# Attention scores as three 64-row products per head, two heads side by side on the array's rows

**Trace summary.** How to read it: one execution, slowest core, us unless ns; L and a number is a source line. 1 busy time by engine, 2 the same in 40 slices (tenths; PEclk the granted TensorE clock), 3 DMA queues, 4 the chain that set the end, 5 groups by cost and what they waited for, 6 DMA issues and landing times.

```text
span 310.5 us, 4121 instructions; the slowest of 8 cores (306.2 to 310.5 us)
## 1 busy us (share of the span) xinstructions
PE 254.0 (82%) x1284; PEld 192.3 (62%) x1284; DVE 232.5 (75%) x387; ACT 198.1 (64%) x421; POOL 168.4 (54%) x184
## 2 busy tenths in 40 slices
PE   8599779999889999899899677679947678544595
PEld 8488658777678787698687466468833235332142
DVE  1755566867666869988988996846863999997993
ACT  1565697998986789979979846440485589720000
POOL 2573345227545437776374497732683697825900
PEclk9899999999979999999999979989875998955879
DMA  6972432632542213644625435103930000000003
GB/s 165 307 201 92 126 104 78 169 101 70 143 131 68 68 34 103 183 157 121 186 77 167 130 76 182 50 0 108 298 138 0 0 0 0 1 2 0 0 0 135
DMA packets 15349, 30.82 MB, mean 99 GB/s; under 512 B 1888, under 2 KB 2016, under 8 KB 14816
## 3 DMA queue, kind: packets, MB, share of 16 engines
q1 hardware_dynamic: 15328, 30.56, 33.2%
HBM read 27.41 MB, written 1.05 MB: 92 GB/s over the span
## 4 chain that ended last, share of the span: by engine, by line
PE 51%; DVE 22%; issue 11%; ACT 8%; DMA 4%; POOL 3%; SPq 0%; DVEq 0%; POOLq 0%; ACTq 0%
PE banks L956 9%; PE banks L1034 7%; PE banks L948 7%; PE banks L1015 6%; PE banks L1133 4%; PE banks L1026 3%; DVE conv L880 3%; PE banks L1005 3%; PE banks L1027 3%; PE banks L1006 3%; DVE chunk_max L889 3%; DVE hidden L873 2%; DMA x_sb<-in_x 2%; ACT probs L558 2%; PE banks L975 2%
## 5 line engine op out<-in xcount | busy, mean ns | idle before, releaser
L434 POOL TENSOR_SCALAR probs<-probs,inv_sum 128x512 f32<-128x512 f32 x64 | 43.6, 694 | 69.4 <-DVE inv_sum L749 69.3
L558 ACT ACTIVATE probs<-banks,neg_max 128x512 f32<-128x512 f32 x64 | 43.6, 688 | 14.6 <-DVE neg_max L744 14.2
L754 DVE TENSOR_TENSOR ptL<-banks,ptH 128x512 fp32r<-128x512 f32 x64 | 41.2, 682 | 9.0 <-ACT ptH L566 8.9
L744 DVE TENSOR_REDUCE neg_max<-banks 128x2 f32<-128x1024 f32 x32 | 38.9, 1217 | 3.2 <-PE banks L1006 2.9
L1015 PE MATMUL banks<-consts,probs 128*128 128x128 f32 x256 | 37.3, 287 | 4.8 <-DVE ptL L754 4.1
L1015 PEld LDWEIGHTS banks<-consts,probs 128*128 128x128 f32 x256 | 30.8, 147 | 12.2 <-POOL probs L434 5.7
L1026 PE MATMUL banks<-ptH,vHL 128*128 128x512 f32 x64 | 26.8, 418 | 12.7 <-issue 7.6
L566 ACT CAST ptH<-banks 128x512 fp32r<-128x512 f32 x64 | 34.7, 593 | 2.7 <-PE banks L1015 2.3
L1005 PE MATMUL banks<-kHH,qHL 128*128 128x512 f32 x64 | 27.7, 432 | 0.1
L1027 PE MATMUL banks<-ptL,vHL 128*128 128x512 f32 x64 | 25.9, 405 | 0.0
L1006 PE MATMUL banks<-kL,qHL 128*128 128x512 f32 x64 | 25.6, 401 | 0.0
(11 more groups left out here) (129 smaller groups left out, 616.4 us busy)
## 6 DMA issues: line engine op xcount, KB each, us to landing
prep<-in_w SPq DMA_DIRECT2D x48, 256.0 KB, 3.4
act_out<-in_w SPq DMA_DIRECT2D x4, 1024.0 KB, 11.9
stage<-in_wk SPq DMA_DIRECT2D x8, 256.0 KB, 2.8
stage<-in_wq SPq DMA_DIRECT2D x8, 256.0 KB, 3.3
stage<-in_wv SPq DMA_DIRECT2D x8, 256.0 KB, 3.5
kHH<-kHH SPq DMA_DIRECT2D x16, 128.0 KB, 2.4
stage<-in_wo SPq DMA_DIRECT2D x8, 256.0 KB, 4.1
x_sb<-in_x SPq DMA_DIRECT2D x2, 512.0 KB, 5.8
```

Of the source, the lines that this page charges most:

```text
L434: pool.tensor_scalar(tile, tile, inv_sum[:, u % 2, q:q + 1], 1.0, ALU.mult, ALU.mult).then_inc(probs_done, 1)
L558: act.activation(probs[:, u % 2, q], scores[:, u % 2, q], ACT.Exp, bias=neg_max[:, u % 2, q:q + 1], accum_out=row_sum[:, u % 2, q:q + 1]). ...
L744: dve.tensor_reduce(neg_max[:, u % 2], scores[:, u % 2], AX_X, ALU.max, negate=True).then_inc(max_done, 1)
L754: dve.tensor_tensor(pt_tile(ptL, u, q), turned[:, q], pt_tile(ptH, u, q).bitcast(F32), ALU.subtract).then_inc(pt_low, 1)
```

**Timings so far.**

- time: 311.38 us
- profiled execution: 312.25 us; span of the slowest core 310.5 us
- TensorE matmuls: 254.0 us busy (82%), 1284
- VectorE: 232.5 us (75%), 387
- ScalarE: 198.1 us (64%), 421
- GpSimd: 168.4 us (54%), 184
- chain that ended last: TensorE 51%, VectorE 22%, issue 11%, ScalarE 8%, DMA 4%

**Task.**

```python
# x, ctx: (8, 512, 512) f32;  16 heads of 64
q = (layernorm(x) @ Wq.T + bq);  k = ctx @ Wk.T + bk;  v = ctx @ Wv.T + bv
scores = einsum('bhqd,bhkd->bhqk', q, k) / 8
attn = softmax(scores, axis=-1)
x = x + tanh(g_xattn) * (einsum('bhqk,bhkd->bhqd', attn, v) as (b, s, 1024)) @ Wo.T
# then a gated feed-forward block: layernorm, quantise, w1 (512 -> 2048, weights rounded to
# -1/0/1), depthwise conv over 3 tokens, silu, quantise, w2 (2048 -> 512)
```

**Patch.** A unit becomes a quarter of a pair of heads by another order: unit u is head u % 2 of the pair u // 4, query half (u % 4) // 2. `score(i)` makes units 2i and 2i + 1 together, for both heads of the pair: Q and K stand as qH, qL, kH, kL with head 0 on partitions 0 to 63 and head 1 on 64 to 127, and each product is a matmul of 64 rows per head, the two heads in turn. All four score banks are written by one `score`, which waits for the exponentials of both units before. The high and the low part of a Q or K projection are one 128-row instruction each; the DMA copies of K and the zero padding are gone. The turned probabilities have buffers for two heads, the two heads of a pair are weighed in the first two units of the next pair, and the last two at the end. The order tables of the engines and the places of the tasks are new.

```diff
-LATER_TASKS = sorted([(1, 0, "V", 1)] + [(4 * p, 1, "K", p + 1) for p in range(NP - 1)] + [(4 * p + 2, 1, "Q", p + 1) for p in range(NP - 1)]
-                     + [(4 * p + 3, 1, "V", p + 2) for p in range(NP - 2)])
+LATER_TASKS = sorted([(1, 0, "V", 1)] + [(4 * p, 1, "K", p + 1) for p in range(NP - 1)] + [(4 * p + 1, 1, "Q", p + 1) for p in range(NP - 1)]
+                     + [(4 * p + 2 + (p == 0), 1, "V", p + 2) for p in range(NP - 2)])
...
-W1_TOTAL_AT = 13
+W1_TOTAL_AT = 14
...
 PE_ORDER = [
-    ("turn", "score", "task"),
-    ("score", "weigh", "turn"),
-    ("score", "task0", "turn", "task1"),
-    ("weigh", "turn", "score", "task"),
+    ("turn", "task", "weigh"),
+    ("score", "turn", "task", "weigh"),
+    ("turn", "task"),
+    ("score", "turn", "task"),
 ]
 ACT_ORDER = [
-    ("turned", "task", "exp", "split", "sum"),
-    ("upper", "turned", "exp", "split", "sum"),
-    ("turned", "task", "split", "sum", "exp"),
-    ("upper", "turned", "task", "exp", "split", "sum"),
+    ("turned", "exp", "task", "split", "sum"),
+    ("upper", "exp", "turned", "task", "split", "sum"),
+    ("exp", "turned", "upper", "task", "split", "sum"),
+    ("turned", "exp", "task", "split", "sum"),
 ]
 DVE_ORDER = [
     ("max", "turned", "task", "clip"),
-    ("max", "turned", "context", "clip"),
-    ("turned", "max", "task", "clip"),
-    ("max", "turned", "task", "context", "clip"),
-]
...
+    ("context", "max", "turned", "task", "clip"),
+    ("max", "turned", "context", "task", "clip"),
+    ("max", "turned", "task", "clip"),
 ]
...
+def weighed_at(u):
+
+    return 2 * (u // 4) - 2 + u % 4 if u >= 4 and u % 4 < 2 else None
+
+
+def evicted_at(u):
+
+    return weighed_at(u - 1) if u > 4 else None
...
-            qHL, kHH, kL = sb("qHL", [P, 2, 2, S], F32R, attention), sb("kHH", [P, 2, 2, S], F32R, attention), sb("kL", [P, 2, 2, S], F32R, attention)
+            qH, qL, kH, kL = (sb(n, [P, 2, S], F32R, attention) for n in ("qH", "qL", "kH", "kL"))
...
-            ptH, ptL = sb("ptH", [P, TC, S], F32R, attention), sb("ptL", [P, TC, S], F32R, attention)
+            ptH, ptL = sb("ptH", [P, TC, 2, S], F32R, attention), sb("ptL", [P, TC, 2, S], F32R, attention)
...
-            t = 2 * (u % 2) + q
-            return pt[:, :, t * P:(t + 1) * P]
+            t = 2 * (u % 4 // 2) + q
+            return pt[:, :, u % 2, t * P:(t + 1) * P]
...
-            wait(eng, scores_done, 4 * (which - 1))
+            wait(eng, scores_done, 2 * (which - 1))
...
-                    dst, bias = (qHL, bq8) if kind == "Q" else (kHH, bk_sb)
-                    a = which % 2
-                    ins = act.activation(dst[0:64, a, 0], acc[0:64], ACT.Identity, bias=bias[0:64, which:which + 1])
-                    if (kind, which) == ("Q", 0):
-                        ins.then_inc(head0_high, 1)
-                    act.activation(dst[64:128, a, 1], acc[64:128], ACT.Identity, bias=bias[64:128, which:which + 1]).then_inc(task_high, 1)
+                    dst, bias = (qH, bq8) if kind == "Q" else (kH, bk_sb)
+                    act.activation(dst[:, which % 2], acc, ACT.Identity, bias=bias[:, which:which + 1]).then_inc(task_high, 1)
...
-                    if u % 2 == 0 and q == 0:
-                        wait(act, pv_done, u // 2)
+                    if u % 4 < 2 and q == 0:
+                        wait(act, pv_done, 2 * (u // 4) - 1 + u % 2)
...
+                    (high, low), bias = ((qH, qL), bq8) if kind == "Q" else ((kH, kL), bk_sb)
+                    a = which % 2
+                    dve.scalar_tensor_tensor(low[:, a], acc, bias[:, which:which + 1], high[:, a].bitcast(F32), ALU.add, ALU.subtract).then_inc(task_low, 1)
...
-                dve.wait_ge(scores_done, u + 1)
+                dve.wait_ge(scores_done, u // 2 + 1)
...
+            def score(i):
+
+                pair, half = i // 2, i % 2
+                a = pair % 2
+                wait(pe, exp_done, 4 * i)
+                if half == 0:
+                    pe.wait_ge(task_low, nth("Q", pair))
                 for q in range(2):
-                    cols = slice((2 * (u % 2) + q) * P, (2 * (u % 2) + q + 1) * P)
-                    pe.matmul(scores[:, u % 2, q], qHL[:, a, head, cols], kHH[:, a, head], start=True, stop=False)
-                    mm = pe.matmul(scores[:, u % 2, q], qHL[:, a, head, cols], kL[:, a, head], start=False, stop=True)
+                    cols = slice((2 * half + q) * P, (2 * half + q + 1) * P)
+                    for n, (queries, keys) in enumerate(((qH, kH), (qH, kL), (qL, kH))):
+                        for head in range(2):
+                            rows = slice(64 * head, 64 * head + 64)
+                            mm = pe.matmul(scores[:, head, q], queries[rows, a, cols], keys[rows, a], start=(n == 0), stop=(n == 2))
                 mm.then_inc(scores_done, 1)
...
             turn(UNITS - 1)
+            weigh(H - 2)
```

More of the change, by code:

```diff
@@ L73, in _split_unit @@
     if kind == "V":
-        return 8 * n - 8 + block[2] if n > 1 else 1
+        return 8 * n - 9 + block[2] if n > 1 else 1
     return WO_SPLIT_FROM + n // 2
@@ L251, in gated_cross_attention_block @@
         task_done, task_high, task_low = sem("task_done"), sem("task_high"), sem("task_low")
-        k_copied = [sem("k_copied0"), sem("k_copied1")]
         scores_done, max_done, exp_done, inv_done, probs_done = (sem(n) for n in ("scores_done", "max_done", "exp_done", "inv_done", "probs_done"))
@@ L267, in gated_cross_attention_block @@
         right_biased, max_read = sem("right_biased"), sem("max_read")
-        head0_high, head0_low = sem("head0_high"), sem("head0_low")
         stored = sem("stored")
-        k_padded = sem("k_padded")
         dve_step = sem("dve_step")
@@ L349, in load_piece @@
                 sp.dma_start(prep[:, g % PREP_STAGES], src).then_inc(prep_in[g % PREP_STAGES], 16)
[L351 to L356, removed]
             half_x = x.rearrange("t p d -> p t d")
@@ L373, in _ @@
             load_block(5)
-            copy_k(0)
             load_block(6)
@@ L387, in _ @@
                         load_piece(g + PREP_STAGES)
-                for kind, which in tasks_of(u, 1):
-                    if kind == "K":
-                        copy_k(which)
             sp.wait_ge(pv_done, H)
@@ L407, in _ @@
             pool.memset(ones[:], 1.0).then_inc(ones_set, 1)
-            pool.memset(kL[:].bitcast(F32), 0.0).then_inc(k_padded, 1)
             def split_low(i):
@@ L582, in _ @@
                     high_part(*task)
-                for step in ACT_ORDER[u % 4] if u < LAST_UNITS else ACT_ORDER_LAST[u - LAST_UNITS]:
-                    if step == "upper" and u > 1:
-                        upper_rows(u // 2 - 1)
+                for step in ACT_ORDER[u % 4]:
+                    if step == "upper" and u > 4:
+                        upper_rows(evicted_at(u))
                     elif step == "turned" and u > 0:
@@ L603, in _ @@
             turned_high(UNITS - 1)
+            upper_rows(H - 2)
             upper_rows(H - 1)
@@ L688, in low_part @@
                 n = nth(kind, which)
-                if (kind, which) != ("Q", 0):
-                    dve.wait_ge(task_high, n)
+                dve.wait_ge(task_high, n)
                 acc = task_bank(n)
@@ L801, in _ @@
                             low_part(*task)
-                    elif step == "context" and u % 2 == 1 and u > 1:
-                        add_context(u // 2 - 1)
+                    elif step == "context" and u > 4:
+                        add_context(evicted_at(u))
                     elif step == "clip":
@@ L812, in _ @@
             turned_low(UNITS - 1)
+            add_context(H - 2)
             add_context(H - 1)
@@ L925, in terms, with project @@
                 return (aH, bH), (aL, bH), (aH, bL)
-            def project(kind, which, half=None):
+            def project(kind, which):
                 n = nth(kind, which)
                 acc = task_bank(n)
[L931 to L937, removed]
+                wait(pe, task_high, previous_on_bank(n))
+                wait(pe, task_low, previous_on_bank(n))
+                if kind == "V":
+                    pe.wait_ge(weight_low, nth_block("V", which // 2, 1))
+                elif kind != "X":
+                    pe.wait_ge(weight_low, nth_block(kind, which))
                 if kind == "X":
@@ L951, in project @@
                 else:
-                    chunks = range(DC) if half is None else range(half * DC // 2, (half + 1) * DC // 2)
-                    n = 3 * chunks[0]
-                    for c in chunks:
+                    n = 0
+                    for c in range(DC):
                         for a, b in terms(weights[kind], (xnH, xnL) if kind == "Q" else (ctH, ctL)):
@@ L957, in project @@
                             n += 1
-                if half != 0:
-                    mm.then_inc(task_done, 1)
+                mm.then_inc(task_done, 1)
             def project_first(kind):
@@ L987, in _ @@
```

(36 more changed lines are left out.)

**Effect.** Slower: a run takes 5.6% more time than it did.

The changed kernel takes 329.13 us (median of 5 runs, 326.85 to 332.49) against 311.32 us of the kernel before: the ratio is 1.0555, 95% interval 1.0512 to 1.0599. Medians here hold every run, the ratios leave out disturbed ones, so kernels are compared by their ratios to the kernel before.

A forecast was written before the change was run, and what follows sets the result against it. The prediction took TensorE as nearly setting the pace: 311.4 us, less 7.4 for paired score matmuls and 2 for shorter waits, plus 1 for lost double buffering and 1.5 for the end, gives 304.5 us, range 299 to 311.

The forecast's parts named there:

- The heads side by side: Score matmuls: both heads of a pair run together, six slots, 1.38 us for two units; 0.23 us less per unit, 7.4 us.
- The way to a slower kernel that was named: Score matmuls not side by side: twelve slots, 2.76 us instead of 1.84, 16 steps add 14.7 us; 323 us.
- the 0.13 given to slower: Whole kernel: the chance given to a slower time, beside 0.82 for faster and 0.05 for same.
- The work taken off ScalarE and VectorE: Per pair two 64-row activations and two 64-row subtractions vanish: 11.0 and 12.0 us of busy time over eight pairs.
- TensorE nearly sets the pace: From 60 to 180 us TensorE is busy 109.9 of 120 us, so cheaper score matmuls save 7.4 us.
- Shortens the waits on these engines, perhaps 2 us: Lighter ScalarE and VectorE save perhaps 2 us of the 10 us TensorE idles from 60 to 180 us.
- The lost double buffering of the scores, 1 us: The next four score banks wait for both units' exponentials; tasks placed ahead cover most, 1 us charged.
- The longer end, 1.5 us: At the end head 14 is weighed after the last turn, then copy and addition free its bank; 1.5 us charged.

**Why the prediction was wrong.**

The main cause of the slowdown is the order of two steps on ScalarE. In the second and third unit of every pair of heads the changed kernel makes the exponentials of the next unit before it copies the last turned tile (the transposed probabilities) out of PSUM; before the change the copy always came first. VectorE's next step needs this copy, so the two engines wait for each other in turn. With only that put back, and every other part of the change kept, the kernel took 319.34 us, a ratio of 1.0169 to the kernel before, where the whole change has 1.0555: 12.0 of the 17.3 us. VectorE's wait for the copy fell from 25.3 us to 2.1 us (60 to 200 us, core 3 of each), and ScalarE's wait for the row maxima from 30.1 to 9.3 us.

Point by point:

- **The heads side by side: right.** Twelve 64-row matmuls show six starts, 0.23 us apart, as forecast. The Trainium skill says the same in "TensorE: Matmul & The Clock Gate", Part 3, on packing small matmuls: those on different row groups run at the same time. The trace agrees: each of the six starts holds two. The way to a slower kernel that was named, twelve separate slots, did not happen; the kernel got slower by another way, so the 0.13 given to slower doesn't stand for the mechanism that came. (Its 323 us also left terms out: 14.7 us more, with the forecast's own 2 us off and 2.5 us on, make 326.6 us.)
- **The work taken off ScalarE and VectorE: right in size.** 11.0 and 12.0 us were forecast; ScalarE's busy time fell from 198.1 to 185.4 us, VectorE's from 232.5 to 223.4 us. That a 128-row instruction takes no longer was said of rows that hold 64-row ones alone; it came true, 701 ns against 688 on ScalarE and 747 against 750 on VectorE.
- **"TensorE nearly sets the pace", so 7.4 us less of its work are 7.4 us less time: a step that failed.** It was read from busy shares of about 92% between 60 and 180 us, taken as a limit that would carry over. With each head scored by itself, one unit ahead, and all three products kept, TensorE had an estimated 22 us more to do than in the changed kernel, and the time rose by only 4.9 us; that run also had the double buffering of the scores back, so the two effects are mixed. Without the third product, and all else the same, the time was 2.2 us less for an estimated 14.7 us less work. In the units with the exponentials ahead of the copy the pace is set by a chain through VectorE and ScalarE: row maxima 1.2 us, exponentials 1.4, the copy's first half 0.6, the low part 1.3, then the VectorE steps queued behind it, then the next maxima, 6.1 us in all, against 5.4 us for a mean unit before. TensorE keeps a part: four cores that were granted 0.81 of the clock took some 96 us from unit 4 to unit 20, four at the full clock in the same execution under 90.
- **"Shortens the waits on these engines, perhaps 2 us": wrong in sign, and the step that cost the most.** ScalarE's exponentials waited 6.6 to 11.2 us for the maxima before and some 30.1 us after, VectorE's low part 4.4 to 4.9 us for the copy before and 25.3 to 25.6 us after. The diff's tables of engine orders, which the sum put at nothing, did that: with the copy put back ahead of the exponentials these waits were 7.4 to 11.1 us and 2.1 to 2.4 us, and the kernel was 12.0 us faster.
- **The lost double buffering of the scores, 1 us: not the main cause.** Given back within the changed kernel, with two of the three products kept so that TensorE's score time equals that of before, it gained nothing: 332.35 us, ratio 1.0641. In the kernel before, the same single buffering cost 9.6% by itself: TensorE waited 24.8 us for exponentials between 60 and 200 us, the changed kernel 2.6 to 4.2 us. The cost belongs to the pair of buffer and order. With the copy put first TensorE still waited 10.6 to 11.9 us for exponentials in the whole execution (0.1 us before the change), and no run gave the buffers back in that order, so a share in the remaining 5.3 us stays open.
- **TensorE's clock: not in the sum.** Behind an idle stretch of 3.37 us eight transposes took 1.94 us instead of 1.09, with the granted clock at one half, 1.2 GHz. Over the window from 20 to 230 us a core had 27 to 37 us at the half clock after, 4 to 10 before (and 11 to 14 more at 0.81), and 14 to 24 with the copy put first. With filler matmuls in the gap, the four cores that held the full clock took 45.8 to 46.4 us from unit 20 to 28 instead of 49.0, so the clock adds some 3 us to the waits there; in the kernel's own time that didn't show, as the four other cores were granted 0.81.
- **The longer end, 1.5 us: mis-sized.** From the exponentials of the last unit to the copy of the last head's rows it took 8.5 us before and 15.2 after, 6.7 us more. The second last head is now weighed after the last turn, on core 7 in eight matmuls 0.43 us apart (220.0 to 223.2 us, half clock), and the last head waits for its bank. With the copy put first 13.3 us remain, 4.8 us over the kernel before: the largest part of what the copy doesn't explain, ahead of 2.9 us between units 20 and 28. No run took the end apart.

Three other orders were tried on the changed kernel, and each made it slower. Spreading the projections as before gave a ratio of 1.0824, and the K projection between two turns 1.1008; there it waited 16.7 us for its weights. Low parts ahead of the maxima gave 1.0741, though TensorE's wait for them fell from 12.8 to 4.9 us: the wait that TensorE shows got shorter and the kernel slower, while the exponentials waited 2 to 4.5 us more for the maxima that were put off.

**What to carry to other kernels.**

When a diff changes the tables by which engines order their steps, write out one period of the new order for the two engines that hand tiles to each other, step by step with the measured durations, and see whether the producer's step can run beside the consumer's; sums of busy time say nothing on that. A reordering of two steps, the copy and the exponentials, was worth 12 us here, more than the 7.4 us that the cheaper matmuls were forecast to bring. And a wait on the busiest engine may be only where a chain between two half-busy engines comes out: look for waits that grew on them first.

**What the runs showed of the hardware.**

The three 64-row matmuls of head 0 and then the three of head 1, issued in that order, still ran in pairs: twelve in six starts 0.23 us apart, the first products of both heads together at 102.55 us. The Trainium skill says in "TensorE: Matmul & The Clock Gate", Part 3, that matmuls keep their issue order; by these records the second head's first product started with the first head's first, three places ahead of it in the program. The measurement decides for this case; whether the array starts them so, or the records or the compiled program hold another order than the source, no run here tells.

In the run with filler matmuls four of eight cores were granted 0.81 of the clock from about 60 to over 200 us, a level that the other cores of the same execution, at 1.00 and 0.50 in turn, did not show. They were cores 0, 1, 6 and 7, two of each die. In the kernel before all eight cores were granted 0.81 for 11 to 14 us, from 216 to 219 us on.
